# A decoder layer on eight cores: the order of weight loads, roundings and remainders, the place of one state product, and the number of warm-up matmuls are changed

### What does this kernel compute?

```python
def attn(x):                         # state-space layer, 2 heads of 64
    u = (x @ Wp + bp) * B            # (b, 256, 128)
    h = scan(h[t] = sigmoid(l) * h[t-1] + u[t])
    z = (h @ C per head) @ Wo + bo + x
    return layernorm(z) * gamma + beta

def xattn(q, ctx):                   # correlation by Fourier transform along the 256 tokens
    Q, K, V = q @ wq, ctx @ wk, ctx @ wv
    corr = irfft(rfft(Q) * conj(rfft(K)))
    v, lag = top_k(corr, 5)          # per channel
    out = sum_i softmax(v)[i] * roll(V, lag[i] % 32, within the head)
    return out @ wo

def ffn(x):
    cont = sigmoid(x @ enc_w + enc_b) @ s2c_w + s2c_b        # 512 -> 1024 -> 64
    comb = top-2 of softmax(router(cont)), 8 experts
    moe = sum_e comb[e] * (relu(cont @ e_w1[e] + e_b1[e]) @ e_w2[e] + e_b2[e])
    dec = sigmoid(sigmoid(moe @ c2s_w + c2s_b) @ dec_w + dec_b)
    return layernorm(dec) * ln_g + ln_b

x = layernorm(x + attn(x)); x = layernorm(x + xattn(x, ctx)); x = layernorm(x + ffn(x))
```

### What was edited?

The same work is issued in another order on all engines. The load of wv goes ahead of that of the second context; the encoder's weights are loaded after the first sequence's state product has been summed rather than after the first layer's last norm. ScalarE rounds enc0 and enc1 (the halves of the encoder's weights) earlier. GpSimd makes the remainder of wo before the first real part of the spectrum, those of enc0 and enc1 after the first spectrum has been split, those of dec0 and dec1 after the encoder and after the expert choice, adds the last norm's shift inside the loop over the experts, and starts later with its first work. TensorE runs the second sequence's state product ahead of the first values, and 12 in place of 3 warm-up matmuls before its first product. VectorE takes the scan's input out of the scan, and moves it and the state's remainder forward.

```diff
-WARM = (5, 3)
+WARM = (5, 12)
@@ SyncE: loads
+                sp.dma_start(wv_raw, dram3(t["L0_xattn_wv"])).then_inc(s["wv_in"], 16)
                 sp.dma_start(cin[1], cv[1]).then_inc(s["c_in1"], 16)
-                sp.dma_start(wv_raw, dram3(t["L0_xattn_wv"])).then_inc(s["wv_in"], 16)
...
-                sp.wait_ge(s["x1"], B * TT)
+                sp.wait_ge(s["z"], TT)
+                sp.wait_ge(s["xb"], 1)
+                sp.wait_ge(s["xp_made"], B)
                 for i in range(2):
                     sp.dma_start(enc_raw[:, 2 * i:2 * i + 2], encd[:, 2 * i:2 * i + 2]).then_inc(s[f"enc{i}_in"], 16)
+                sp.wait_ge(s["x1"], B * TT)
                 sp.dma_start(ln, t["ffn_ln"].partition_broadcast(P)).then_inc(s["ffn_ln_in"], 16)
@@ GpSimd
+                pool.wait_ge(s["ctx_lo"], 1)
                 shifted(0)
                 weight("wk0")
                 weight("wk1")
                 root(0)
+                pool.wait_ge(s["h_lo"], 2)
                 weight("wv0")
                 root(1)
                 weight("wv1")
+                shifted(1)
+                root(3)
                 weight("wq0")
-                root(3)
                 weight("wq1")
-                shifted(1)
                 weight("idft")
                 prepared()
                 root(4)
+                weight("wo")
                 real_part(0)
-                weight("wo")
-
+
+                pool.wait_ge(s["sp_lo"], 2)
+                weight("enc0")
+                weight("enc1")
+                real_part(1)
                 pool.wait_ge(s["x1"], B * TT)
...
-                real_part(1)
...
-                weight("enc0")
                 root(2)
-                weight("enc1")
                 root(5)
...
-                for i in range(GT):
-                    nc.gpsimd.tensor_tensor(x1[:, i, :], x1[:, i, :], shift, ALU.add).then_inc(s["xb2"], 1)
-                weight("dec0")
-                weight("dec1")
...
+                pool.wait_ge(s["sg_lo"], HK + 1)
+                weight("dec0")
+                pool.wait_ge(s["cb"], 1)
+                weight("dec1")
...
                     nc.gpsimd.tensor_tensor(acc, acc, part_e[:, e % 2, :], ALU.add).then_inc(s["acc"], 1)
+                    if e >= NE - 2 - GT:
+                        i = e - (NE - 2 - GT)
+                        nc.gpsimd.tensor_tensor(x1[:, i, :], x1[:, i, :], shift, ALU.add).then_inc(s["xb2"], 1)
@@ ScalarE
                 key_spectra(0)
+                state(1)
                 weight("wv0")
...
-                state(1)
                 keys_imaginary(0)
...
                 prepared()
+                weight("wo")
+                act.wait_ge(s["neg"], B)
+                act.wait_ge(s["out_made"], B * TT)
+                weight("enc0")
                 key_spectra(1)
                 first_norm(1)
-                weight("wo")
                 spectrum(0)
                 keys_real(1)
                 keys_imaginary(1)
+                weight("enc1")
                 query_spectra(1)
...
                 blocks(0)
-                weight("enc0")
                 mixed(0)
...
                 blocks(1)
-                weight("enc1")
                 mixed(1)
@@ TensorE
+                ssm_out(1)
                 values(0, 0)
-                ssm_out(1)
                 values(0, 1)
@@ VectorE
-                def scanned(b):
+                def scan_input(b):
                     dve.wait_ge(s["xp_made"], b + 1)
                     nc.vector.tensor_scalar(u, bank[XP[b]][:, 0:S], in_bias, in_scale, ALU.add, ALU.mult).then_inc(s["u"], 1)
+
+                def scanned(b):
                     dve.wait_ge(s["u"], b + 1)
                     nc.vector.tensor_tensor_scan(h, lam, u, 0.0, ALU.mult, ALU.add).then_inc(s["h"], 1)
...
-                moments(z[0], 0)
+                summarised_at = summarised(z[0], 0)
+                scan_input(1)
                 rests("fxk_hi", "fxk_lo", 0, fx, DK[0])
                 scanned(1)
+                aggregated(0, summarised_at)
                 centred(0)
+                state_rest(1)
                 residual(0)
-                state_rest(1)
```

More of the change, by code:

```diff
@@ L466, in _ @@
                 root(4)
+                weight("wo")
                 real_part(0)
-                weight("wo")
+                pool.wait_ge(s["sp_lo"], 2)
+                weight("enc0")
+                weight("enc1")
+                real_part(1)
                 pool.wait_ge(s["x1"], B * TT)
-                pool.wait_ge(s["pool_lo"], pool_at("wo"))
+                pool.wait_ge(s["pool_lo"], pool_at("enc1"))
+                pool.wait_ge(s["sp_re"], 2)
                 for i, (ap, value) in enumerate(((k2[upper, :].bitcast(F32), 0.0), (k2[64:65, :].bitcast(F32), 1.0), (k2[96:97, :].bitcast(F32), 1.0),
@@ L492, in _ @@
                 pool.wait_ge(s["gT_made"], 2 * B)
-                for i in range(GT):
-                    nc.gpsimd.tensor_tensor(x1[:, i, :], x1[:, i, :], shift, ALU.add).then_inc(s["xb2"], 1)
-                weight("dec0")
-                weight("dec1")
-                pool.wait_ge(s["xb2"], GT)
-                pool.wait_ge(s["pool_lo"], pool_at("dec1"))
                 nc.gpsimd.memset(ct[upper, :].bitcast(F32), 0.0).then_inc(s["ct_zero"], 1)
                 pool.wait_ge(s["ct_zero"], 1)
+                pool.wait_ge(s["sg_lo"], HK + 1)
+                weight("dec0")
+                pool.wait_ge(s["cb"], 1)
+                weight("dec1")
+                pool.wait_ge(s["pool_lo"], pool_at("dec1"))
                 pool.wait_ge(s["acc0"], 1)
@@ L1252, in rests, with summarised, moments @@
                         minus(pair(w, 1, i), bank[bk][:, :], pair(w, 0, i), s[lo])
-                def moments(src, k):
+                def summarised(src, k):
                     for i in range(TT):
                         at_ = steps.mark(nc.vector.bn_stats(stat[:, k, i, :], src[i]))
-                    aggregated(k, at_)
+                    return at_
+                def moments(src, k):
+                    aggregated(k, summarised(src, k))
                 def aggregated(k, at_):
@@ L1406, in _ @@
                 rests("xT_hi", "xT_lo", 0, xT, XIN[0])
+                scan_input(0)
                 scanned(0)
```

### What did one profiled run look like?

How to read it: one execution, slowest core, us unless ns; L and a number is a source line. 1 busy time by engine, 2 the same in 40 slices (tenths; PEclk the granted TensorE clock), 3 DMA queues, 4 the chain that set the end, 5 groups by cost and what they waited for, 6 DMA issues and landing times.

```text
span 220.3 us, 2880 instructions; the slowest of 8 cores (214.1 to 220.3 us)
## 1 busy us (share of the span) xinstructions
PE 192.3 (87%) x1053; PEld 162.4 (74%) x1053; DVE 166.2 (75%) x292; ACT 117.8 (53%) x192; POOL 84.0 (38%) x62
## 2 busy tenths in 40 slices
PE   7299969998959999979999976989999999999930
PEld 5166747996849799768799865967778877888930
DVE  2269994879799798998785999257988884336873
ACT  3475259543931234551868962475787747652420
POOL 2040949596490079208227828000044220003340
PEclk9769999999996999985999999699999999999996
DMA  6899992000399769995000000000000000000012
GB/s 158 230 295 177 310 293 106 1 4 0 104 312 202 147 156 219 209 268 205 0 0 3 1 0 0 3 0 0 0 3 3 0 0 0 0 3 0 26 71 95
DMA packets 12558, 19.84 MB, mean 90 GB/s; under 512 B 2688, under 2 KB 4928, under 8 KB 12544
## 3 DMA queue, kind: packets, MB, share of 16 engines
q1 hardware_dynamic: 12304, 19.53, 34.0%
q10 hardware_dynamic: 144, 0.10, 0.1%
q0 software_dynamic: 96, 0.03, 0.1%
HBM read 18.58 MB, written 1.05 MB: 89 GB/s over the span
## 4 chain that ended last, share of the span: by engine, by line
PE 54%; DVE 18%; DMA 9%; ACT 6%; issue 5%; SPq 4%; POOL 2%; POOLq 0%; DVEq 0%; ACTq 0%
PE bank L832 24%; PE bank L822 18%; DMA wv_raw<-in_L_xattn_wv_dram 9%; PE bank L998 6%; DVE act L1233 5%; PE bank L961 3%; DVE stat L1546 2%; POOL rstd L426 1%; POOL wv L435 1%; DVE e L1233 1%; SPq L352 1%; DVE y L1571 1%; DVE tix L1352 1%; PE bank L885 1%; DVE top L1351 1%
## 5 line engine op out<-in xcount | busy, mean ns | idle before, releaser
L1233 DVE TENSOR_TENSOR act<-sig,act 128x512 fp32r<-128x512 f32 (+1 forms) x11 | 16.4, 1505 | 10.3 <-ACT sig L722 10.2
L508 POOL TENSOR_TENSOR acc<-acc,part_e 128x512 f32<-128x512 f32 x6 | 7.8, 1298 | 32.7 <-DVE part_e L1508 32.6
L998 PE MATMUL bank<-gT,enc_hi 128*128 128x256 f32 (+1 forms) x104 | 19.8, 324 | 0.3 <-ACT gT L517 0.3
L426 POOL TENSOR_TENSOR rstd<-var,mhalf 128x1 f32<-128x1 f32 x8 | 6.6, 830 | 32.6 <-DVE var L1552 32.6
L998 PEld LDWEIGHTS bank<-gT,enc_hi 128*128 128x128 f32 x104 | 16.1, 206 | 1.4 <-DVE x L1388 0.6
L517 ACT ACTIVATE fx<-bank 128x512 fp32r<-128x512 f32 x8 | 4.7, 594 | 17.6 <-PE bank L822 17.6
L822 PE MATMUL bank<-cT,wv 128*128 128x256 f32 x96 | 12.1, 284 | 2.1 <-POOL wv L435 2.1
L832 PE MATMUL bank<-k,e1b 128*128 128x512 f32 (+1 forms) x36 | 13.4, 380 | 0.5 <-DVE k L1476 0.5
L822 PEld LDWEIGHTS bank<-cT,wv 128*128 128x128 f32 x96 | 11.8, 191 | 2.6 <-issue 2.5
L1513 DVE SCALAR_TENSOR_TENSOR eh<-bank,eh 128x512 fp32r<-128x512 f32 x16 | 10.7, 686 | 3.5 <-ACT eh L750 3.4
L961 PE MATMUL bank<-wo,oN 128*128 128x512 f32 x48 | 13.3, 437 | 0.0
(11 more groups left out here) (239 smaller groups left out, 559.2 us busy)
## 6 DMA issues: line engine op xcount, KB each, us to landing
enc_raw<-in_L_ffn_enc_w_dram SPq DMA_DIRECT2D x2, 1024.0 KB, 6.7
e1a_raw<-in_L_ffn_e_w_dram SPq DMA_DIRECT2D x2, 1024.0 KB, 11.4
dec_raw<-in_L_ffn_dec_w_dram SPq DMA_DIRECT2D x2, 1024.0 KB, 16.4
cin<-in_ctx_dram SPq DMA_DIRECT2D x2, 512.0 KB, 12.3
wk_raw<-in_L_xattn_wk_dram SPq DMA_DIRECT2D x1, 1024.0 KB, 13.0
wv_raw<-in_L_xattn_wv_dram SPq DMA_DIRECT2D x1, 1024.0 KB, 19.8
wq_raw<-in_L_xattn_wq_dram SPq DMA_DIRECT2D x1, 1024.0 KB, 22.0
wo_raw<-in_L_xattn_wo_dram SPq DMA_DIRECT2D x1, 1024.0 KB, 16.3
```

Source lines behind the costliest of these rows:

```text
L426: nc.gpsimd.tensor_tensor(rstd2[:, k, i:i + 1], var2[:, k, i:i + 1], mhalf[:, 0:1], ALU.pow).then_inc(s["rstd2"], 1)
L508: nc.gpsimd.tensor_tensor(acc, acc, part_e[:, e % 2, :], ALU.add).then_inc(s["acc"], 1)
L998: mm = nc.tensor.matmul(enc_bank(k, tokens)[:, tokens], enc[i][:, c, here], gT[:, j, c, tokens], start=(i, j, c) == (0, 0, 0), stop=j == 1 ...
L1233: nc.vector.tensor_tensor(dst, a, b_, ALU.subtract).then_inc(done, 1)
```

### How fast was the old version?

| | before |
|---|---|
| time of the profiled execution, us | 222.11 |
| its span on the slowest core (core 1), us | 220.3 |
| spans of the eight cores, us | 214.1 to 220.3 |
| busy, us: PE / DVE / ACT / POOL | 192.3 / 166.2 / 117.8 / 84.0 |

### What was expected?

TensorE was taken to bound the kernel nearly everywhere, the change acting where it stands still. The terms 4.5 + 2.6 + 2 + 1 - 1.5 gave 8.6 us of 221.9, so 213.3 us, between 209.5 and 218.

### Faster or slower?

Faster: a run takes 4.7% less time than it did.

The kernel takes 211.28 us in the median, against 221.75 us before (four runs of each); the ratio is 0.953 (0.948 to 0.9575). The profiled execution after took 211.15 us, with spans of 205.6 to 209.3 us (before: 222.11 us, 214.1 to 220.3 us). Busy time after, in us: PE 189.2, DVE 151.4, ACT 118.3, POOL 83.8. VectorE is busy for 14.8 us less with the same 292 instructions: what went is time in which an operation had begun and stood. In what follows, a stand or a wait is such time without progress. SBUF is the memory on the core that holds the tiles, except those called bank; these lie in PSUM, where TensorE leaves its results.

The account below looks back on a forecast made before the run.

Parts of the forecast that it names:

- The encoder: Encoder stage: taking dec0, dec1 and the shifts out gains 4.5 us, 3.5 for two TensorE stalls and about 1 for the clock.
- the clock's part: After the encoder's two stalls: about 1 us gained for a clock that was granted at 0.87.
- The first correlation: At the first correlation: wo's remainder comes earlier and no longer holds up the spectrum's, gaining 2.6 us.
- The first 40 us: At the first values: the state product fills TensorE's 2.09 us gap on wv's remainder and wv lands earlier, gaining 2 us.
- The warm-up: Before TensorE's first product: it fills a stretch in which the weights are still landing, gaining nothing.
- The top lags of the second sequence: Second sequence's top lags: they no longer meet enc0, gaining 1 us.
- the charge for the new place of the encoder's remainders: Behind the first spectrum: enc0 and enc1 beside norm remainders and first top lags, enc0 rounded before key spectra; costs 1.5 us.

### Why was the prediction right in sum, and wrong in several of its terms?

The main cause of the measured 10.5 us is that most of GpSimd's long subtractions no longer run beside VectorE operations that TensorE is waiting for. An operation of VectorE with two operands in SBUF waits until the GpSimd subtraction that it meets has ended: beside a subtraction of 128 by 2048 elements of 4.6 to 5.5 us, an operation of 0.68 us took 4.97 us, and one of 128 by 2 elements 4.26 us. Two runs show that in the encoder this, and not the amount of work, is the cause. With the two remainders of the decoder's weights put back into the encoder stage, and nothing else, the kernel took 4.1 us more. With these two instructions cut into eight pieces each, in the kernel before and in their old place, it took 5.2 us less than before. Put back one at a time, the subtractions of the decoder's weights, of the encoder's and of wo cost 4.1, 1.8 and 1.5 us, the last with an interval that includes none; the rest of the 10.5 us is known from traces alone.

The Trainium skill, page "SBUF — State Buffer", section "Who interferes with whom", says that a VectorE instruction with two inputs in SBUF contends with a GpSimd instruction that reads SBUF, and that the loser blocks until the other has ended. The traces agree: such an operation took 4.94 us beside a subtraction of 5.44 us, while operations with one input in PSUM kept their 0.68 us beside one of 4.60 us.

Point by point, on core 2, which had full TensorE clock from 15 to 140 us before and after, and on the other cores where they differ:

- The encoder was forecast to gain 4.5 us, 3.5 from two stands and 1 from the clock behind them. On the four cores whose clock was full in this stage before, core 2 among them, it gained 4.0 us (34.5 to 30.5 us). On the other four, the slowest core among them, the grant had fallen to 0.50 for 3.4 us in it, and it gained 5.5 us (36.0 to 30.5). So the clock's part was right on half of the cores and nothing on the rest.
- The first correlation was forecast to gain 2.6 us by moving the remainder of wo. Its stage became 3.3 us shorter (3.9 in the mean of the eight cores). With wo alone put back, the stretch from it to the second values took 2.2 us more in that mean, and the kernel 1.5 us more, with an interval that includes no change. The mechanism was right, the size nearly so.
- The first 40 us were forecast to gain 2 us, because the second state product would fill a wait for wv, and because wv would land earlier. The size was partly luck: to the first query transform the eight cores gained 0.03 to 2.8 us, 1.25 in the mean, and core 2 gained 2.3. The wait was 2.09 us on the core that was read, and 0 to 1.1 on the seven others. The product does fill it: with this product alone put back behind the first values, TensorE waited for wv on all eight cores, for 0.7 to 1.5 us, though no difference of time could be measured. The earlier landing shows no gain on the core that was read: wv landed at 27.3 in place of 29.7 us, but GpSimd began its remainder at 30.8 us in both. The rest is that the first state product starts earlier, on core 2 at 16.7 in place of 18.6 us. There the remainder of the bias rows takes 0.68 us in place of 2.67, since GpSimd's first addition now starts behind it; the first input product ends 0.8 us sooner behind the longer warm-up; and the second input landed 1.3 us sooner in this execution. How these three share the 1.9 us was not tried.
- The warm-up was put at nothing, since it fills a stretch in which weights are still landing. That it did nothing is not borne out: on the slowest core the twelve matmuls behind it took 1.70 us in place of 2.93, at a grant of 1.00 in place of 0.50. The same core's grant then fell to 0.50 from 16.5 to 23.3 us. What the warm-up was worth in all was not tried, so this term stays open.
- The top lags of the second sequence were forecast to gain 1 us, as they would no longer meet the remainder of the encoder's first half; their stage gained 1.15. Right.
- The step that failed is the charge for the new place of the encoder's remainders, 1.5 us. It was 4.0 (4.7 in the mean of the eight cores): the norm remainders of the second sequence and the top lags stood beside them, TensorE waited 1.4 and 2.0 us, and the stage grew from 8.85 to 12.88 us. The prediction had named the place, but gave no row for its price.
- The step that was missing is what the old place of the second half of these weights cost. There it ran beside the offset of the second norm, a tiny operation that ScalarE needed before TensorE could transpose the tokens, and TensorE waited 2.4 us. That stage gained 2.6 us, which no term of the sum held. In the trace of the slowest core the wait was hidden, because TensorE was still busy there at a granted clock of 0.74. Timeline of core 2 before, where L435 is the remainder of the weights, L1273 the offset and L986 the transposition:

```profile
98.09 4.57 POOL L435 TENSOR_TENSOR enc_lo<-enc_raw,enc_hi 128x2048 fp32r<-128x2048 f32 x1
98.42 4.26 DVE L1273 SCALAR_TENSOR_TENSOR nmr<-mv,rstd 128x2 f32<-128x2 f32 x1
...
104.29 1.09 PE L986 MATMUL bank<-tab,x 128*128 128x128 f32 x8 [2.44 <-ACT x L648]
```

These last two misses, 2.5 us too little charged and 2.6 us of gain not counted, cancel, which is why 213.3 us was close to 211.3. That is luck: neither size follows from the other. Put back to their old places, the encoder's remainders cost 1.8 us more than in the new ones; cut into pieces in the new places, they cost 4.0 us less.

### What carries over to other kernels?

When one engine's long instruction holds up another engine, ask first which short operations run beside it and who waits for them, then either move it to a stretch where the operations of the other engine have an operand in PSUM, or cut it: eight pieces in the old place gave as much in the encoder as the new order did. Look for such stands in a wide list of operations, tiny ones included, on a core that runs at full clock, since a slower core hides waits behind TensorE; and read a wait on all cores before pricing it, since the one for wv was 2.09 us on one core and 0 to 1.1 on the others. After a move, charge the new place with every operation that stands there in turn, not with the first alone.

### What did the runs show of the hardware that was not expected?

The wait does not depend on the size of the waiting operation: one of 128 by 2 elements took 4.27 us beside a GpSimd instruction of 4.58 us. One operand in SBUF can be enough: in the changed kernel an operation of 128 by 2 elements with a single input (the variance of a norm) took 1.75 us beside GpSimd's addition of 2.39 us, and 0.17 us elsewhere on the same core. The wait does depend on what GpSimd's instruction does: in the kernel before, two remainders of the spectrum took 5.24 us together beside the subtraction of wo, and 1.28 us beside a memset of 3.53 us, which has no input. Cut into pieces of 256 columns, two subtractions in 16 pieces took 12.60 us where two instructions of 2048 columns took 10.00, with VectorE's operations let in between the pieces.
